# Splitting one more pair of tiles in layers 1 and 2 of a field-interaction kernel

### What does this kernel compute?

```python
x0 = xk = inputs                                     # [2048, 39, 16]
for idx, (W, b) in enumerate(params):
    z = relu(einsum('bhd,bkd,hks->bsd', x0, xk, W) + b[None, :, None])
    if idx != 2:
        xk = z[:, :64, :]; direct.append(z[:, 64:, :])
    else:
        direct.append(z)
logit = sum(concatenate(direct, axis=1), axis=-1)    # [2048, 256]
h = concatenate([logit, dense_ctx], axis=1)
y = relu(relu(h @ W_top1 + b_top1) @ W_top2 + b_top2) @ W_top3
```

### What does the change do?

The group of tiles 10 and 11 of layers 1 and 2 changes from WHOLE to OWN: its product goes to own_prod, ScalarE casts it, and VectorE subtracts both tiles in one instruction (PLAIN). The order of the group's steps on TensorE changes with it. The last group's second tile (tile 19, whose lower and upper 64 rows hold the high and the low part) gets its low weights in a product of 128 rows, made with the low step, for which the upper half of those weights is set to zero once; before, this was a product of 64 rows in the high step. The gathers on GpSimd come after other subtractions: four after layer 0's, two after layer 2's last, and one after each of layer 1's.

```diff
--- before.py
+++ after.py
@@ -36,20 +36,24 @@
 GROUPS = {
     0: [((LAST_0, SHORT_0), OWN), ((0, 1), SHARED), ((2, 3), WHOLE), ((4,), WHOLE)],
     1: [((0, 1), SHARED), ((2, 3), WHOLE), ((4, 5), SHARED), ((6, 7), WHOLE), ((8, 9), SHARED),
-        ((10, 11), WHOLE), ((12, 13), SHARED), ((18, 19), OWN), ((14, 15), WHOLE), ((16, 17), WHOLE)],
+        ((10, 11), OWN), ((12, 13), SHARED), ((18, 19), OWN), ((14, 15), WHOLE), ((16, 17), WHOLE)],
 }
 GROUPS[2] = GROUPS[1]
 
 ORDER = {
     0: [(0, "high"), (1, "high"), (0, "low"), (2, "whole"), (1, "low"), (3, "whole")],
     1: [(0, "high"), (1, "whole"), (0, "low"), (2, "high"), (3, "whole"), (2, "low"),
-        (4, "high"), (5, "whole"), (4, "low"), (6, "high"), (7, "high"), (6, "low"),
-        (8, "whole"), (7, "low"), (9, "whole")],
+        (4, "high"), (5, "high"), (6, "high"), (4, "low"), (5, "low"), (7, "high"),
+        (8, "whole"), (6, "low"), (7, "low"), (9, "whole")],
 }
 ORDER[2] = ORDER[1]
 
-LOW_AFTER = {0: {1: 0}, 1: {8: 7}, 2: {8: 7}}
+LOW_AFTER = {0: {1: 0}, 1: {6: 5, 8: 7}, 2: {6: 5, 8: 7}}
+
+PLAIN = (10, 11)
 REDUCE_AT = 7
+
+GATHERS_AFTER = {(0, 1): 4, (2, 6): 2, (1, 0): 1, (1, 2): 1, (1, 4): 1, (1, 6): 1}
 P_RING, HI_RING = 8, 4
 
 SPLIT = {layer: sorted(t for tiles, kind in GROUPS[layer] if kind != WHOLE for t in tiles) for layer in GROUPS}
@@ -66,6 +70,11 @@
         self.s, self.shared, self.own = s, shared, own
 
         self.at = {}
+
+    @property
+    def short(self):
+
+        return self.kind == OWN and self.tiles != PLAIN
 
     @property
     def done_at(self):
@@ -401,6 +410,7 @@
                 for r in range(2):
 
                     part = lows[len(lows) // 2 * r:len(lows) // 2 * (r + 1)]
+                    f = 0
                     for k, g in enumerate(part):
                         low_part(LOOP, g, Counts(LOOP, j))
                         if k == 0:
@@ -408,8 +418,11 @@
                             pool.sem_inc(pool_waited, 1)
                             pool.wait_ge(turned_ready, TURNS * (2 * j + 1 + r))
                             pool.sem_inc(pool_waited, 1)
-                        for f in range(FIELDS * k // len(part), FIELDS * (k + 1) // len(part)):
-                            gather(f, r)
+                        for _ in range(GATHERS_AFTER.get((g.phase.layer, g.i), 0)):
+                            if f < FIELDS:
+                                gather(f, r)
+                                f += 1
+                    assert f == FIELDS
             for g in LAST.groups:
                 if g.kind == SHARED:
                     low_part(LAST, g, Counts(LAST, LOOPS))
@@ -426,6 +439,9 @@
             dve.wait_ge(w_hi_ready, 1)
             nc.vector.tensor_tensor(w_lo[:], raw, w_hi[:].bitcast(f32), ALU.subtract).then_inc(w_lo_ready, 1)
             dve.wait_ge(w_lo_ready, 1)
+            for layer in (1, 2):
+                k = SPLIT_LIST.index((layer, SHORT_K))
+                nc.vector.tensor_tensor(w_lo[KEPT:, k, :], raw[KEPT:, k, :], raw[KEPT:, k, :], ALU.subtract)
             nc.vector.tensor_copy(w_hi[64:96, short_0, :], w_lo[64:96, short_0, :].bitcast(f32)
                                   ).then_inc(weights_ready, 1)
 
@@ -433,6 +449,10 @@
 
                 dve.wait_ge(hi_ready, before.splits + g.s + 1)
                 p, hi = 2 * p_slot(section, g), 2 * hi_slot(section, g)
+                if g.tiles == PLAIN:
+                    nc.vector.tensor_tensor(prod_lo[:, p:p + 2, :], own_prod[:], prod_hi[:, hi:hi + 2, :].bitcast(f32),
+                                            ALU.subtract).then_inc(vector_lo_ready, 1)
+                    return
                 nc.vector.tensor_tensor(prod_lo[:, p, :], own_prod[:, 0, :], prod_hi[:, hi, :].bitcast(f32),
                                         ALU.subtract)
                 at = slice(32, 64) if g.phase.layer == 0 else slice(64, 128)
@@ -673,10 +693,7 @@
                             pe.wait_ge(hi_ready, before.splits + g.s + 1)
                             for i, t in enumerate(g.tiles):
                                 k = SPLIT_LIST.index((p.layer, t))
-                                if g.kind == OWN and i == 1:
-                                    if p.layer > 0:
-                                        last = nc.tensor.matmul(z, w_lo[0:KEPT, k, :], prod_hi[0:KEPT, hi + 1, :],
-                                                                start=False, stop=False)
+                                if g.short and i == 1:
                                     continue
                                 nc.tensor.matmul(z, w_hi[:, k, :], prod_hi[:, hi + i, :],
                                                  start=first and i == 0, stop=False)
@@ -690,7 +707,10 @@
                             for i, t in enumerate(g.tiles):
                                 k = SPLIT_LIST.index((p.layer, t))
                                 rows = 96 if short and i == 1 else 128
-                                moving = prod_hi[0:rows, hi + 1, :] if g.kind == OWN and i == 1 else prod_lo[:, ring + i, :]
+                                if g.short and i == 1 and not short:
+
+                                    nc.tensor.matmul(z, w_lo[:, k, :], prod_hi[:, hi + 1, :], start=False, stop=False)
+                                moving = prod_hi[0:rows, hi + 1, :] if g.short and i == 1 else prod_lo[:, ring + i, :]
                                 last = nc.tensor.matmul(z, w_hi[0:rows, k, :], moving,
                                                         start=False, stop=final and i == len(g.tiles) - 1)
                         last.then_inc(step_done, 1)
```

### Where does the old version spend its time?

One profiled execution on the slowest core, in us unless ns is written; L12 is line 12 of the kernel. 1 busy time (PEld: TensorE's weight loads), 2 busy tenths in 40 slices (PEclk: granted clock), 3 DMA queues, 4 the chain that ended last, 5 costly groups with the idle time before them and its releaser, 6 DMA issues.

```text
span 2635.9 us, 31593 instructions
## 1 busy us (share of the span) xinstructions
PE 2468.7 (94%) x7776; PEld 1442.3 (55%) x7776; DVE 2076.0 (79%) x1989; ACT 1224.7 (46%) x1433; POOL 1976.2 (75%) x1204
## 2 busy tenths in 40 slices
PE   0689999999999999999999999999999999999998
PEld 0345555555555555555555555555555555555554
DVE  0568897788878888689887888778887789869883
ACT  0334454445545445445544445444544545445542
POOL 6587887688777788687886788768878688766652
PEclk9989999999999999999999999999999999999998
DMA  2988998599886998689886899968888599869970
GB/s 87 215 183 214 218 217 209 154 215 215 209 188 170 210 225 209 154 210 218 211 207 158 208 220 218 209 164 211 213 205 213 152 219 222 208 161 220 225 171 0
DMA packets 293115, 509.62 MB, mean 193 GB/s; under 512 B 34312, under 2 KB 54544, under 8 KB 292640
## 3 DMA queue, kind: packets, MB, share of 16 engines
q1 hardware_dynamic: 272912, 501.99, 79.4%
q0 software_dynamic: 19968, 5.15, 1.8%
q10 hardware_dynamic: 16, 0.01, 0.0%
HBM read 496.79 MB, written 10.23 MB: 192 GB/s over the span
## 4 chain that ended last, share of the span: by engine, by line
POOL 42%; issue 22%; PE 15%; DMA 9%; SPq 8%; DVE 3%; ACT 1%; POOLq 0%; DVEq 0%; ACTq 0%
POOL prod_lo L383 27%; POOL emb L375 15%; PE acc L670 8%; DMA ids_sb<-ids 4%; DMA x_rep<-x_dram 3%; PE acc L694 2%; SPq L316 2%; SPq L303 2%; PE acc L683 2%; PE acc L681 2%; SPq L299 2%; DVE prod L489 1%; SPq L313 1%; DMA x_dram<-h 1%; DMA shifts<-x_dram 1%
## 5 line engine op out<-in xcount | busy, mean ns | idle before, releaser
L383 POOL TENSOR_TENSOR prod_lo<-prod,prod_hi 128x1024 fp32r<-128x1024 f32 x576 | 1374.3, 2389 | 495.3 <-ACT prod_hi L578 487.6
L489 DVE TENSOR_TENSOR prod<-x,x_rep 128x1024 f32<-128x1024 f32 x1152 | 1337.3, 1216 | 308.8 <-PE acc L683 156.4
L670 PE MATMUL acc<-prod,w_whole 128*128 128x512 f32 x2944 | 1399.2, 596 | 0.4
L578 ACT CAST prod_hi<-prod 128x1024 fp32r<-128x1024 f32 x576 | 603.4, 1048 | 574.8 <-DVE prod L489 547.2
L670 PEld LDWEIGHTS acc<-prod,w_whole 128*128 128x128 f32 x2944 | 558.7, 190 | 412.2 <-issue 341.9
L694 PE MATMUL acc<-prod_lo,w_hi 128*128 128x512 f32 x1344 | 665.4, 565 | 65.7 <-POOL prod_lo L383 64.7
L375 POOL DMA_INDIRECT emb<-tbl,ids_sb x624 | 601.8, 964 | 130.5 <-issue 101.7
L681 PE MATMUL acc<-prod_hi,w_hi 128*128 128x512 f32 x1344 | 604.1, 449 | 37.2 <-ACT prod_hi L578 37.1
L683 PE MATMUL acc<-prod_hi,w_lo 128*128 128x512 f32 x1344 | 532.3, 396 | 0.0
L694 PEld LDWEIGHTS acc<-prod_lo,w_hi 128*128 128x128 f32 x1344 | 241.5, 190 | 351.3 <-issue 224.5
L681 PEld LDWEIGHTS acc<-prod_hi,w_hi 128*128 128x128 f32 x1344 | 253.4, 189 | 147.6 <-issue 67.5
(11 more groups left out here) (32 smaller groups left out, 582.7 us busy)
## 6 DMA issues: line engine op xcount, KB each, us to landing
x_rep<-x_dram SPq DMA_DIRECT2D x576, 512.0 KB, 12.0
shifts<-x_dram SPq DMA_DIRECT2D x384, 256.0 KB, 5.3
x_rep<-x_dram SPq DMA_DIRECT2D x64, 384.0 KB, 10.6
own_last_sb<-x_dram SPq DMA_DIRECT2D x64, 256.0 KB
shifts<-x_dram SPq DMA_DIRECT2D x256, 64.0 KB
own_sb<-x_dram SPq DMA_DIRECT2D x64, 256.0 KB
emb<-tbl,ids_sb POOLq DMA_INDIRECT x624
x_dram<-h SPq DMA_DIRECT2D x32, 312.0 KB
```

Of the source, the lines that this page charges most:

```text
L383: nc.gpsimd.tensor_tensor(prod_lo[:, p:p + 2, :], prod[:, p:p + 2, :], prod_hi[:, hi:hi + 2, :].bitcast(f32), ALU.subtract).then_inc(pool_ ...
L489: nc.vector.tensor_tensor(to, x.unsqueeze(1).to_broadcast([128, n, COLS]), operand, ALU.mult).then_inc(prod_ready, 1)
L578: nc.scalar.copy(prod_hi[:, hi:hi + 2, :], src).then_inc(hi_ready, 1)
L670: last = nc.tensor.matmul(z, w_whole[:, k, :], prod[:, ring + i, :], start=first and i == 0, stop=final and i == len(g.tiles) - 1)
```

### What were the times without the change?

| | |
|---|---|
| Time, median of 3 runs | 2633.59 us |
| The profiled execution: its own time, its span | 2637.71 us, 2635.9 us |
| TensorE matmul (PE) busy | 2468.7 us, 94% |
| TensorE weight load (PEld) busy | 1442.3 us, 55% |
| VectorE (DVE) busy | 2076.0 us, 79% |
| ScalarE (ACT) busy | 1224.7 us, 46% |
| GpSimd (POOL) busy | 1976.2 us, 75% |
| Granted TensorE clock, mean | 0.992 of full |

### Did it help?

The edit saved 1.4% of the run time.

The changed kernel takes 2596.81 us (median of 4 runs, 2596.39 to 2599.09), the kernel before 2633.84 us in the same comparison. The ratio is 0.9861, 95% interval 0.9844 to 0.9878: 37 us less, where 114 us less was forecast, and outside the forecast range of 2455 to 2590 us.

What follows compares the result with a forecast made beforehand. The prediction took TensorE's array as the bound: savings of 44 + 46 + 32 = 122 us gave 2512 us. VectorE, taking over for part of each chunk, gave at most 2547 us; it took 2520 us, range 2455 to 2590 us.

Steps and rivals of the forecast that it cites:

- TensorE is the limit before: Whole kernel before: the array bounds the steady part, busy for 94% of the span, with VectorE next at 79%.
- 44 us for the split tiles: Tiles 10 and 11, layers 1 and 2: splitting saves 0.34 us in each of 128 phases, 44 us in all.
- 46 us for making the 64-row product one of 128 rows: Low-weight product on TensorE: the 46.3 us of idle in front of its weight loads should go.
- Half of the 64.7 us of waiting for GpSimd would vanish by the new order of the gathers: Layer 2's low parts: GpSimd runs them without gathers, so TensorE's waiting falls by half, counted as 32 us.
- VectorE takes over, at most 2547 us: VectorE limits part of each chunk: 2232 us busy plus 315 us of other idle, if none is absorbed, makes 2547 us.
- The other side: New subtraction awaits ScalarE's cast, next PSUM product awaits it: 0.9 us per phase adds 115 us, 2660 us; slower 0.09.
- The likely case: Whole kernel: the gain lands between the sums of 2512 and 2547 us, taken as 2520 us; faster by over 0.2% 0.87.
- the sum without VectorE (2512 us): TensorE's savings alone: 44 + 46 + 32 = 122 us off gives 2512 us, before VectorE's added work is counted.

### Why was the prediction wrong?

The main cause: the change took 111 us of work from TensorE, but two other limits then held the time. VectorE's new subtraction of tiles 10 and 11 and its waits for ScalarE's casts made VectorE's work for a chunk 36.08 us long, against 36.27 us of TensorE before. And GpSimd's gathers for later chunks, four of which were moved to a place that suited a VectorE running ahead, kept GpSimd from the first subtraction of layer 2, for which TensorE then waited. With two of these four gathers moved behind layer 1 the kernel took 2572 us, with all but 16 of the subtraction's 1024 columns left out 2572 us, with both 2540 us, against 2597 us for the changed kernel and 2520 us forecast. In a round of a chunk's three phases with no other work on TensorE, the two edits together brought the middle from 36.41 to 34.80 us, next to TensorE's own 34.5 us.

- **TensorE is the limit before: right.** In the last chunks, which have no gathers, a chunk takes 36.27 us before, and with the work that the change removes (1.74 us) taken off, 34.5 us; the run with 16 columns of the new subtraction reached 34.1 to 34.7 us there. With gathers a round took 37.33 us in the middle, as TensorE also waited for GpSimd. The busy time does not show the change in full: it fell by 77.5 us, while the work fell by 111 us. The Trainium skill says in Perfetto Trace Analysis, section Identifying the Most-Contended Engine, that matmul busy time is no good measure of how near a kernel is to the roofline because matmuls are pipelined; this trace agrees, by these two numbers.
- **44 us for the split tiles: right as a size.** The weight loads of a float32 tile stand 0.43 us apart and those of a split tile 0.23 us, before and after.
- **46 us for making the 64-row product one of 128 rows: mis-sized, and mostly not on the path.** The forecast counted the idle time in front of the weight load only. By the loads' distances it is 0.53 us per phase, 68 us. Done alone, in the kernel before, it gained 15 us, as TensorE then waited 87.0 instead of 64.7 us for GpSimd.
- **Half of the 64.7 us of waiting for GpSimd would vanish by the new order of the gathers: wrong, this step failed.** The wait became 105.6 us. In the kernel before, the new order alone does what was forecast (25 us faster, wait 34.5 us). In the changed kernel it took 21 us more than the old order. GpSimd needs 7.25 us for layer 0's subtraction and the four gathers, and layer 2's first cast is done 7.7 us after the start of that subtraction in the kernel before with the new order, but 4.5 us after it in the changed kernel, since VectorE no longer waits for TensorE in between; so GpSimd comes to that cast 2.7 us late. The prediction priced the move against the trace of a VectorE that runs ahead, while another term of the same sum took that lead away.
- **VectorE takes over, at most 2547 us: right as to the engine, wrong as a bound; this step failed too.** The forecast kept the 315 us that VectorE had been idle for other reasons than TensorE and added the new work. VectorE was idle for 359 us in the changed kernel, and not as before: its waits for casts in front of subtractions grew from 22 us to 174 us (95.6 in front of the new subtraction, 78.7 in front of the old one). Halving the new subtraction shortened the last chunks by the 1.07 us that VectorE has less to do, from 36.08 to 35.01 us, so VectorE is the limit there; in the chunks with gathers it is not the only one, and the time fell by only 11 us.
- **The other side, a stall of 0.9 us per phase as the new subtraction waits for its cast, 2660 us: the stall came, the time did not.** It is 95.6 / 128 = 0.75 us. The likely case counted nothing for it, and the other side set it on top of 315 us of other idle time that did not all stay. It stands in every variant of the changed kernel (86 to 96 us); no run took it away, so its own price is not shown.

By the spans of the profiled executions, before to after, an estimate: 2635.9 - 111 (TensorE's work) + 41 (its wait for GpSimd) - 6 (its wait for casts, 31.0 after 37.1) + 13 at most (granted clock: 2594.9 x 0.013 = 33.7 us lost against 2635.9 x 0.008 = 21.1) leaves 2573 us; 22 us up to the measured 2594.9 are not assigned. What keeps the time at 2540 us with both edits, 28 us above the sum without VectorE (2512 us), stays open; the middle round, 0.3 us over TensorE's own 34.5 us, leaves little room for it.

### What carries over to other kernels?

When work moves from the limiting engine to the next one, write both engines' strings for one undisturbed round, waits for each other included, and forecast the longer: here TensorE's 34.5 us and VectorE's 36.08 us after the change stood against TensorE's 36.27 us before it, so at most 0.19 us of the 1.74 us could be gained there. Find such a round in the trace, where side work is absent (here the last chunks, which have no gathers). Here a place that was idle in GpSimd's work was idle only while VectorE, which feeds it, ran ahead of TensorE (7.7 us of room against 4.5 us); price such a move together with what the same change does to that lead.

### What was not expected of the hardware?

A weight load of 64 rows among loads of 128 rows came late: 0.55 us after the one before it, and the next came 0.44 us after it, where full loads stand 0.23 us apart with a product still running. Another number of rows is not reason enough, for the load of 96 rows in layer 0 of the same kernel stands 0.23 and 0.24 us from its neighbours:

```profile
1344.11 0.19 PEld L694 LDWEIGHTS acc<-prod_lo,w_hi 128*128 128x128 f32 x1
1344.34 0.19 PEld L694 LDWEIGHTS acc<-prod_hi,w_hi 96*128 96x128 f32 x1
1344.58 0.42 PEld L670 LDWEIGHTS acc<-prod,w_whole 128*128 128x128 f32 x2
```

Why the load of 64 rows came late is not shown. The Trainium skill, TensorE: Matmul & The Clock Gate, section Part 3: Packing small matmuls — row/col tiling, The mechanism, says that weight loads overlap with running matmuls only where the row group differs, and ahead of it that a load into the background weight buffer is pulled ahead of running matmuls too. In this trace full loads, all of the same rows, overlapped 0.23 us apart, as the second of these allows and the first, taken alone, does not.

The mean granted clock moved between the runs: 0.992 in the kernel before, 0.987 in the changed kernel, 0.980 with half of the new subtraction. From 200 to 2500 us it is 1.00 in the kernel before and 0.99 in the changed kernel. In one stretch of the changed kernel it fell to 0.50 (1.2 GHz) from 487.6 to 491.0 us, after TensorE had been idle for 2.01 us, waiting for GpSimd (first a row of the timeline, then stretches: us, busy us of each engine, granted clock, DMA):

```profile
486.41 0.74 PE L714 MATMUL acc<-prod_lo,w_hi 128*128 128x512 f32 x2 [2.01 <-POOL prod_lo L392]
...
484.00:487.60 3.60, 1.59 (x6) 1.00 (x6) 2.91 (x3) 3.51 (x6) 3.60 (x2) 1.00 0.85 266
487.60:491.00 3.40, 3.40 (x7) 1.58 (x6) 3.24 (x3) 1.03 (x2) 3.40 (x3) 0.50 0.81 254
491.00:494.50 3.50, 3.50 (x19) 2.76 (x18) 0.94 (x2) 1.64 (x2) 3.28 (x3) 1.00 0.87 198
```

So part of the price of such waits may be paid in the clock; no run isolates it.
